# The low parts of the hyperbolic rows: from GpSimd to TensorE and ScalarE, with three maxima units ahead at each half

## The diff under test

For the batches that are prepared inside layer b's loop (six of eight; the first two, prepared earlier, stay as they were) ScalarE casts the transposed slice to bf16 (high) and leaves the slice in PSUM. TensorE multiplies that part by a negated identity and accumulates it into the same bank; ScalarE casts what is left (mid), TensorE subtracts that too, and ScalarE casts the rest (low). GpSimd's three operations and ScalarE's fp32 copies are gone there. The four slices' places spread from 1.12 to 1.48 before to twelve places from 1.10 to 1.76. Apart from that, in both layers, the first three maxima units of each half are sorted to place 0 of the half, ahead of its first e unit.

```diff
-PREP_END = {"a": [], "b": ["hypT0", "hypT1", "hypT2", "hypT3"]}
+PREP_END = {"a": [], "b": [part + str(i) for i in range(4) for part in ("hypT", "mid", "low")]}
-          "square": 0.60, "root": 0.74, "sinh": 0.92, "hypT0": 1.12, "hypT1": 1.24, "hypT2": 1.36, "hypT3": 1.48,
+          "square": 0.60, "root": 0.74, "sinh": 0.92, "hypT0": 1.100, "mid0": 1.160, "low0": 1.220, "hypT1": 1.280, "mid1": 1.340, "low1": 1.400,
+          "hypT2": 1.460, "mid2": 1.520, "low2": 1.580, "hypT3": 1.640, "mid3": 1.700, "low3": 1.760,
...
-    items += [(p, ("s", i)) for i, p in enumerate(spread(maxima, end) if s else [])]
+    items += [(p if i >= SBANKS else 0.0, ("s", i)) for i, p in enumerate(spread(maxima, end) if s else [])]
...
 # GpSimd, batch
-                if following >= 2:
+                if following >= 2 and ph == "a":
                     split(pool, pool_chain[ph], ph, b + 2, False)
...
 # ScalarE, side
                     cast = nc.scalar.copy(parts[0:72, 0, i * S:(i + 1) * S], misc[0:72, :])
+                    if early:
+                        if i == 3:
+                            cast.then_inc(s["part_ready"], 1)
+                        nc.scalar.copy(hypT[:, i, :], misc[0:72, :]).then_inc(s["hypT_copied"], 1)
+                    else:
+                        cast.then_inc(s["cut"], 1)
...
+                if name[:3] == "mid":
+                    i = int(name[3])
+                    act.wait_ge(s["rest"], 8 * b + 2 * i + 1)
+                    nc.scalar.copy(parts[0:72, 1, i * S:(i + 1) * S], misc[0:72, :]).then_inc(s["cut"], 1)
...
+                if name[:3] == "low":
+                    i = int(name[3])
+                    act.wait_ge(s["rest"], 8 * b + 2 * i + 2)
+                    nc.scalar.copy(parts[0:72, 2, i * S:(i + 1) * S], misc[0:72, :]).then_inc(s["hypT_copied"], 1)
...
 # TensorE, side
-                        mm = nc.tensor.transpose(misc[0:72, t * P:(t + 1) * P],
-                                                 hyp[:, m:m + 2, :].rearrange("p m r -> p (m r)"), ident)
+                        mm = nc.tensor.matmul(misc[0:72, t * P:(t + 1) * P],
+                                              hyp[:, m:m + 2, :].rearrange("p m r -> p (m r)"), ident,
+                                              is_transpose=True, start=t == 0, stop=t == NT - 1)
...
+                if name[:3] in ("mid", "low"):
+                    j = int(name[:3] == "low")
+                    pe.wait_ge(s["cut"], 8 * b + 2 * i + j + 1)
+                    nc.tensor.matmul(misc[0:72, :], minus_bf[0:72, 0:72], parts[0:72, j, i * S:(i + 1) * S],
+                                     start=False, stop=True, skip_group_check=True).then_inc(s["rest"], 1)
```

More of the change, by code:

```diff
@@ L205, in build_program @@
         tile_no = const[:, C_TILE:C_TILE + FIRST_TILES]
-        cbf = sb("cbf", [P, 5, P], BF16)
-        ident_bf, mask_s, mask_t, before, ones_bf = (cbf[:, i, :] for i in range(5))
+        cbf = sb("cbf", [P, 6, P], BF16)
+        ident_bf, mask_s, mask_t, before, ones_bf, minus_bf = (cbf[:, i, :] for i in range(6))
         half = sb("half", [P, NT * 2 * H])
@@ L325, in build_program @@
                "b": sems("b_", ATT + "dve_prep nc_in nc_ready ln_in ln_ready norm_in norm_out exp_sh "
-                         "log_done root_ready time_ready hyp_ready hypT_ready hypT_copied y_loaded combined rows_step pool_step square_done")}
+                         "log_done root_ready time_ready hyp_ready hypT_ready hypT_copied cut rest y_loaded combined rows_step pool_step square_done")}
         for ph in "ab":
@@ L825, in spread_v, with side @@
                 ins.then_inc(s["v_spread"], 1)
-            def side(ph, name, b, start=False):
+            def side(ph, name, b, start=False, early=False):
                 s = att[ph]
@@ L880, in side @@
                     cast = nc.scalar.copy(parts[0:72, 0, i * S:(i + 1) * S], misc[0:72, :])
-                    if i == 3:
-                        cast.then_inc(s["part_ready"], 1)
-                    nc.scalar.copy(hypT[:, i, :], misc[0:72, :]).then_inc(s["hypT_copied"], 1)
+                    if early:
[4 more added lines that the diff above has]
+                        cast.then_inc(s["cut"], 1)
+                        if i == 3:
+                            act.wait_ge(s["cut"], 8 * b + 7)
+                            act.sem_inc(s["part_ready"], 1)
+                if name[:3] == "mid":
+                    i = int(name[3])
+                    act.wait_ge(s["rest"], 8 * b + 2 * i + 1)
+                    nc.scalar.copy(parts[0:72, 1, i * S:(i + 1) * S], misc[0:72, :]).then_inc(s["cut"], 1)
+                    if i == 3:
+                        act.wait_ge(s["cut"], 8 * b + 8)
+                        act.sem_inc(s["part_ready"], 1)
+                if name[:3] == "low":
+                    i = int(name[3])
+                    act.wait_ge(s["rest"], 8 * b + 2 * i + 2)
+                    nc.scalar.copy(parts[0:72, 2, i * S:(i + 1) * S], misc[0:72, :]).then_inc(s["hypT_copied"], 1)
+                    if i == 3:
+                        act.wait_ge(s["hypT_copied"], 4 * (b + 2) + 4)
+                        act.sem_inc(s["part_ready"], 1)
             def part(ph, b, half, prev, sequence):
@@ L951, in experts @@
                     for name, c in early_at("act", tile) if n == 0 else ():
-                        side("b", name, c - (3 if name in NORM["b"] else 2), start=c == 0)
+                        side("b", name, c - (3 if name in NORM["b"] else 2), start=c == 0, early=True)
                 for name, c in early_at("act", TILES) if n == 0 else ():
-                    side("b", name, c - 2)
+                    side("b", name, c - 2, early=True)
             act.wait_ge(first["const"], 4 * 16)
@@ L1915, in constants @@
     masked = np.where(r[None, :] > r[:, None], MASKED, 0)
-    bf = np.stack([np.eye(P), masked, masked.T, r[:, None] < r[None, :], np.ones((P, P))], 1)
+    bf = np.stack([np.eye(P), masked, masked.T, r[:, None] < r[None, :], np.ones((P, P)), -np.eye(P)], 1)
     return c, bf.astype(mybir.dt.np(BF16))
```

## The program it belongs to

```python
h_tan = log_map0(layernorm(x), curv)
q_hyp = exp_map0(heads(h_tan @ wq_w.T + wq_b), curv)        # 16 heads of 8
k_hyp = exp_map0(heads(h_tan @ wk_w.T + wk_b), curv)
q_time = sqrt(1 / curv + sum(q_hyp * q_hyp, -1))
k_time = sqrt(1 / curv + sum(k_hyp * k_hyp, -1))
attn = softmax((q_time * k_time.T - q_hyp @ k_hyp.T) / sqrt(8))   # 512 x 512 for each head
x = x + (attn @ v_tan) @ wo_w.T + wo_b
# then: router, top 2 of 8 experts, relu MLP 128 -> 512 -> 128, gated sum
```

## The kernel as it stood

| | |
|---|---|
| time, median of 3 runs | 1560.13 us (1558.07 to 1564.25) |
| profiled execution | 1559.87 us, span 1558.0 us |
| TensorE matmul, busy | 1251.6 us (80%) |
| VectorE, busy | 1147.4 us (74%) |
| ScalarE, busy | 886.1 us (57%) |
| GpSimd, busy | 520.4 us (33%) |
| score matmul of the maxima (L1611), 128x512 bf16 | mean 362 ns |
| chain that ended last | PE 48%, DVE 22%, issue 11%, ACT 8%, DMA 5% |

### Profiler output for the unedited kernel

One profiled execution on the slowest core, in us unless ns is written; L12 is line 12 of the kernel. 1 busy time (PEld: TensorE's weight loads), 2 busy tenths in 40 slices (PEclk: granted clock), 3 DMA queues, 4 the chain that ended last, 5 costly groups with the idle time before them and its releaser, 6 DMA issues.

```text
span 1558.0 us, 31827 instructions
## 1 busy us (share of the span) xinstructions
PE 1251.6 (80%) x9085; PEld 725.6 (47%) x9196; DVE 1147.4 (74%) x3374; ACT 886.1 (57%) x2005; POOL 520.4 (33%) x481
## 2 busy tenths in 40 slices
PE   2398897888888798997867777677878788889996
PEld 1244454454444398886212323132323232269996
DVE  5666876877867477885867888788887877647675
ACT  0055554555555466785265756566656556647674
POOL 3201223223121246754222242423333221034654
PEclk9899998999999899998789999898989999999999
DMA  3232112022120223232212121221302020032443
GB/s 115 97 126 84 40 62 99 22 78 83 37 79 16 88 71 92 72 93 70 61 64 79 30 76 46 64 61 30 93 24 85 24 85 16 1 122 75 119 113 84
DMA packets 99137, 108.16 MB, mean 69 GB/s; under 512 B 15946, under 2 KB 84821, under 8 KB 98779
## 3 DMA queue, kind: packets, MB, share of 16 engines
q1 hardware_dynamic: 89748, 88.97, 18.5%
q0 software_dynamic: 9216, 17.07, 3.4%
HBM read 58.32 MB, written 49.12 MB: 69 GB/s over the span
## 4 chain that ended last, share of the span: by engine, by line
PE 48%; DVE 22%; issue 11%; ACT 8%; DMA 5%; SPq 4%; POOL 1%; DVEq 0%; ACTq 0%; another core or an unknown queue 0%; POOLq 0%
PE ps L1645 8%; PE ps L1836 7%; DVE negmax L1322 7%; PE ps L1856 7%; PE ps L1629 7%; PE ps L1611 6%; ACT shared L805 3%; PE ps L1732 2%; DMA stacks<-maxparts 2%; PE ps L1671 2%; PE ps L1614 2%; SPq L543 1%; DVE xn L998 1%; PE ps L1632 1%; DVE rk L1252 1%
## 5 line engine op out<-in xcount | busy, mean ns | idle before, releaser
L805 ACT ACTIVATE shared<-ps 128x512 f32<-128x512 f32 (+3 forms) x1024 | 500.8, 519 | 428.3 <-PE ps L1632 213.7
L1322 DVE TENSOR_REDUCE negmax<-ps 128x1 f32<-128x512 f32 (+3 forms) x864 | 549.7, 662 | 206.1 <-PE ps L1614 113.4
L1629 PE MATMUL ps<-stacks 128*128 128x512 bf16 (+3 forms) x969 | 334.7, 356 | 85.2 <-ACT shared L805 56.3
L1611 PE MATMUL ps<-stacks 128*128 128x512 bf16 (+3 forms) x968 | 324.8, 362 | 89.5 <-DVE negmax L1322 62.6
L1645 PE MATMUL ps<-shared,vones 128*16 128x512 f32 (+3 forms) x2048 | 239.7, 541 | 5.0 <-ACT oT L813 1.1
L1611 PEld LDWEIGHTS ps<-stacks 128*128 128x128 bf16 x1024 | 103.0, 101 | 294.0 <-DVE negmax L1322 204.5
L1629 PEld LDWEIGHTS ps<-stacks 128*128 128x128 bf16 x1024 | 101.3, 100 | 250.2 <-ACT shared L805 184.2
L761 POOL DMA_INDIRECT expert_rows<-shared,row_ids x160 | 160.4, 1003 | 166.0 <-DVE shared L1529 104.4
L710 POOL DMA_INDIRECT expert_lists<-rec_out,slots x128 | 124.5, 973 | 210.7 <-DVE rec_out L1288 175.9
L1856 PE MATMUL ps<-w,stacks 128*128 (+1 forms) x1280 | 175.6, 279 | 9.2 <-DVE stacks L1515 6.6
L1856 PEld LDWEIGHTS ps<-w,stacks 128*128 128x128 f32 x1280 | 158.6, 194 | 13.1 <-issue 12.2
(11 more groups left out here) (231 smaller groups left out, 1833.0 us busy)
## 6 DMA issues: line engine op xcount, KB each, us to landing
part_blocks<-parts SPq DMA_DIRECT2D x96, 144.0 KB
stacks<-part_blocks SPq DMA_DIRECT2D x64, 216.0 KB
part_blocks<-parts SPq DMA_DIRECT2D x96, 128.0 KB
stacks<-part_blocks SPq DMA_DIRECT2D x64, 192.0 KB
shared<-expert_lists SPq DMA_DIRECT2D x160, 66.0 KB, 2.0
shared<-in_wstream SPq DMA_DIRECT2D x16, 322.0 KB, 4.6
ystage<-expert_rows SPq DMA_DIRECT2D x16, 256.0 KB
stacks<-expert_rows SPq DMA_DIRECT2D x16, 256.0 KB
```

The source lines that it names most:

```text
L805: nc.scalar.activation(probs[:, quad % 4, h, 0:w], ps[:, SBANKS + i % EBANKS, 0:w], ACT.Exp, scale=SCALE).then_inc(s["exp_done"], 1)
L1322: nc.vector.tensor_reduce(negmax[:, half, :].rearrange("p (g t q) -> p g t q", g=2, q=NT)[:, g, h0:h0 + nh, q], ps[:, i % SBANKS, 0:nh * w ...
L1611: mm = nc.tensor.matmul(ps[:, i % SBANKS, o:o + w], qstacks[odd][:, first_tile(g) + h, q * P:(q + 1) * P], kstacks[odd][:, first_head(g) + ...
L1629: mm = nc.tensor.matmul(st[:, 0:S - q0], kstacks[odd][:, first_head(g) + h, kt * P:(kt + 1) * P], qstacks[odd][:, first_tile(g) + h, q0:S] ...
```

## A guess before measuring

No engine is full in layer b's attention; TensorE, VectorE and ScalarE run fixed lists in step, so long instructions stall the others, longest from GpSimd's split. 1560 - 22 - 3 - 6 + 7 = 1536 us, range 1518 to 1551.

## Measured

Change in run time: -1.0%.

The changed kernel took 1543.92 us (median of 4 runs, 1542.03 to 1547.47) against 1559.49 us for the kernel before beside it: a ratio of 0.9898, 95% interval 0.9868 to 0.9927, or 16 us less. The forecast was 1536 us, within 1518 to 1551. The profiled execution took 1542.5 us, with a span of 1540.7 us.

A forecast was written before the change was run, and what follows sets the result against it.

The forecast's parts named there:

- Main cause: Layer b's attention: without GpSimd's split, tiny VectorE operations give back 27 us, of which 22 us is taken as gain.
- slower matmuls behind each stall: TensorE in layer b: after idling it resumes with a 0.61 us matmul against a 362 ns mean; 3 us gained.
- The three operations that the forecast named: Tiny VectorE operations with means of 2992, 1152 and 1007 ns over six batches, where some 0.2 us each was expected.
- The heads: Maxima units at the halves' heads fill TensorE's waits for the maxima's DMA, 21.1 us in 22 waits; 6 us gained.
- The price of the new path: Six batches' extra casts, matmuls and handshakes: 14 us of ScalarE, 17 us of TensorE, mostly in slack; 7 us lost.
- The rival: Subtractions hold TensorE's list 0.7 us each, 34 us, and VectorE's stalls were partly hidden: about 1570 us; slower by over 0.5%: 0.05.

## Review

### Why the forecast held, and which two terms were off

**Main cause: right.** The change is faster because GpSimd's split no longer holds up VectorE, which is worth 28 us, and the new path on TensorE and ScalarE takes 10 to 16 us of them back; 15.6 us are left. The forecast said that GpSimd's split (its three operations that make the mid and low parts), above all the last subtraction, stalls tiny VectorE operations, that TensorE then starves for maxima, and that the end of it would be worth 25 us (22 us, and 3 us for slower matmuls behind each stall). With GpSimd's three operations left out of the kernel before, and nothing else changed, the time fell from 1560.8 to 1531.6 us, a ratio of 0.9821: 28 us. With the same operations added to the changed kernel on a spare tile, while the router ran, it rose to 1577.8 us; started after the router's work instead, it was 1552.1 us, and the changed kernel without them took 1543.9 us. It is the coincidence of a GpSimd operation with VectorE operations that have two SBUF inputs that costs, not the load, apart from some 7 us between the last two of these kernels that stay open. In the timelines the blocked operations ended within 0.06 us of GpSimd's (a 128x4 one took 3.55 us, 0.15 us when free), while a reciprocal and a reduction with one SBUF input kept their 0.16 and 0.15 us. The three operations that the forecast named had an excess of about 5.6 us per batch, 28 us in five batches. The forecast had priced this at 27 us, taken 22 us of it as lying on the path, and added 3 us for the matmuls behind each stall. That the excess and the gain are both 28 us does not show that all of it lay on the path: VectorE's busy time fell by 38 us in all, as other operations had been blocked too. Nor do the runs show the 3 us by themselves. Behind one stall the granted clock was 0.50 for 5.6 us, and a matmul of 512 columns took 0.61 us; but from 860 to 1300 us the mean clock was 0.94 before and 0.96 with the three operations left out.

**The heads: wrong.** The heads are the first three maxima units of each half, moved to its start. The forecast was 6 us, since they fill TensorE's waits for the maxima's DMA. They did fill them: with the heads alone that wait fell from 21.1 to 11.3 us. But the time was 1561.0 against 1560.8 us, a ratio of 1.0009, with the wait of the same matmuls for ScalarE's exponentials up from 56.3 to 71.6 us. A wait that is filled is no gain when the next instruction then waits for another engine. With the move in place the heads may give 3 us (1547.3 without, 1543.9 us with them); the intervals overlap, and that stays open.

**The price of the new path: right in kind, too small.** The forecast gave 7 us for four more casts, eight matmuls and the handshakes per batch. It was 16.5 us, give or take 4.5: the kernel with the move but without the heads took 1547.3 us, and 1533.3 us when the subtractions and their waits were left out too. That equals the kernel with no split at all within some 4 us, so ScalarE's extra casts cost nothing that can be measured, and the price lies in the subtractions and the waits of the two engines for each other. One execution of each kernel, read over layer b's attention alone, gives a smaller price, 10 us (568.6 us against 558.4 us). The trace of the changed kernel has terms of that size: 48 subtractions, of 0.22 us each from start to start when they run back to back with others at a granted clock of 1.00 (2.4 GHz), are 10.6 us, and TensorE waited 6.4 us for ScalarE ahead of them; 17 us together. I had counted this work as mostly hidden in TensorE's slack. Most of it was not. The likely reason, which no run shows by itself, is that TensorE's list is in order, so that a matmul put into it delays every score behind it. The granted clock may have a part in the price: from 860 to 1300 us it was 0.93 with the subtractions and 0.96 without.

**The sum.** 28 us gained, 16.5 us paid, and 0 to 3 us from the heads make 11.5 to 14.5 us; measured were 15.6 us, with about 4.5 us of uncertainty either way. The forecast of 24 us had gains of 31 us and a price of 7. That the time still lay within the range is in part luck: the gain from the stalls was 3 us larger than forecast, which made up for some of the heads and the price, and the range was 33 us wide. The rival, that each subtraction would hold TensorE for 0.7 us until ScalarE had cast, so that the kernel would end at 1570 us, named the term that was too small, at twice its price: 0.35 us for each of the 48, most of it the matmul itself and not the wait.

### What to carry to other kernels

When a VectorE operation on a few elements takes microseconds, add start and length and look which GpSimd operation ends at that moment; two-input operations in SBUF are the ones to look at. Before work is moved off GpSimd, try another moment for it: with the operations on a spare tile another moment alone was worth 26 to 28 us, while the move to TensorE and ScalarE paid some 16 us. Whether the kernel before would gain as much if its own split merely started later, no run shows. A filled wait counts only if the instruction behind it has nothing else to wait for. And small matmuls put into TensorE's list are better reckoned in full than as hidden in its slack.

### What the runs showed of the hardware that was not expected

A GpSimd cast with one input blocks as its two-input operations do (1.16 us for a 128x4 multiplication, ended with the cast). The blocked instruction shows as busy, not idle, so the loss hides in VectorE's busy time: of its 1147.4 us before, 1110.6 us are left with the same 3374 instructions. VectorE operations with one operand in PSUM and one in SBUF were not held up: with GpSimd's operations moved behind the router, a 128x512 addition of this kind took 0.68 us in the middle of a GpSimd subtraction of 4.07 us. And 48 ScalarE casts of about 0.58 us in place of 24 fp32 copies of 0.59 us, 24 operations more, changed the time by nothing that can be measured, although ScalarE was busy for 297 of the 440 us from 860 to 1300 us after the change.
